# Vector terms in two buffers, and the row copy for VectorE's next product ahead of a turn of sums

## The chip, the core and the metric

The kernel runs on one core of a Trainium2 chip. A core has five engines, each with its own queue of instructions that it works off in order: TensorE (PE in the profile; its weight loads are PEld), VectorE (DVE), ScalarE (ACT), GpSimd (POOL) and SyncE (SP, which here only issues DMAs). Engines wait for each other by semaphores. The metric is the time of one execution in microseconds, the median of several runs.

## The reference

Two layers of message passing over a graph of 6250 nodes and 106,250 edges, on rows of 160 numbers (64 scalars, 32 vectors of 3 components). Each layer normalises its input, gathers the source node's row for each edge, forms messages and sums them by destination node. The change lies in the last part, the update of the second layer, which works node by node:

```
xs, xv = node_features[:, :64], node_features[:, 64:].reshape(n, 32, 3)
a0, a1 = agg[:, :64], agg[:, 64:].reshape(n, 32, 3)
u0 = einsum('nu,nv,uvw->nw', xs, a0, Wu_ss) * INV64 + einsum('nui,nvi,uvw->nw', xv, a1, Wu_vv) * c
u1 = einsum('nu,nvi,uvw->nwi', xs, a1, Wu_sv) * c2 + einsum('nui,nv,uvw->nwi', xv, a0, Wu_vs) * c2
return node_features + concat(u0 + xs @ Lu_s * INV8, u1 + einsum('nui,uw->nwi', xv, Lu_v) * INV_SQRT32)
```

## The kernel before

The edge stages take the first 2890 us or so and are the same in both kernels. The update stage (`update_stage`, L1264 on) follows. It takes the nodes in 50 blocks of 125 (`TB`), four to a chunk of 500 (`NB`), 13 chunks, the last with two blocks. A chunk has 24 steps (`OPS`), a block six of them (`PERIOD`).

Two threads of work are woven together by hand, step by step.

First, the product of both vector inputs (`Wu_vv`). In each step TensorE copies rows of the node's vectors to all partitions (`copy_rows`, L1486, into the PSUM tile `rep`, of which there is one). VectorE multiplies that by the turned sums (`product`, L1601, into one of three slots of `prod`), and TensorE sums the product into `total` (`contract`, L1495). Within a step TensorE's queue holds the copy for step g+1, the sum of step g, and then a fill.

Second, the fills. A block has four scalar fills (`scalar_matrix`, L1507), which ScalarE scales out (`y_terms`, L1429, 16 small instructions a fill), and two vector fills (`vector_matrix`, L1521), into one slot of PSUM (`ym[:, M_AT]`). VectorE multiplies a vector fill by the three components of a vector into three pieces of `terms` (`vector_terms`, L1570): pieces 0 to 2 (k = 0) from the first fill, read in steps 2 and 3 of the block, pieces 3 to 5 (k = 1) from the second, in step 5 and step 0 of the next block. The next vector fill waits until all three are done.

GpSimd then adds the two halves of `terms` for each component (`halve`, L1365): for components 0 and 1 into `half`, added once more into `quarter` (L1372), for component 2 into `whole`. After that it adds the scaled scalar terms (`y_half`, L1378). Once a chunk it also adds the second table of sums (L1355). VectorE reduces all these (`vec`, L1581; `y_sum`, L1589) in the next block. `terms` has one buffer: piece i of a block with k = 0 waits until GpSimd has read component i of the block before (semaphore `halved`).

The slot of the vector fills serves twice more. In steps 12, 15, 18 and 21 (`TURNS`) TensorE turns a quarter of the next chunk's sums in it (`turn_sums`, L1462), and ScalarE copies that out (`a_s`, `a_v`, L1411). In step 9 (`TOTAL_AT`) it turns `total` of the chunk before (`turn_total`, L1473), and VectorE adds it to `y_sum` (L1608). Both turns stand at the end of their step, behind the fill, and wait until VectorE has read the terms out of the slot.

Of the kernel before, what the change touches and what calls it, by code (L numbers as in the profile page):

```python
# [9 lines left out]
ALU = mybir.AluOpType  # L10
# [4 lines left out]
TE, TB = 128, 125  # L15
S, V = 64, 32
# [1246 lines left out]
def update_stage(nc, a, d, sb_in, ps_in, sems, u, ident, N):  # L1263


    q = sems("upd_", "loaded0 loaded1 sums0 sums1 chain a_wide turned a_t m y drained rep prod done "
                     "total_t total terms halved quartered reduced y_halved y_reduced summed out stored0 stored1")
    NB, OPS = 4, 24
    NC = NB * TB
    BLOCKS, CHUNKS = N // TB, -(-N // NC)  # L1270
# [6 lines left out]
    TURNS, TOTAL_AT, CLOSE_AT, WIDEN_AT = {12: 0, 15: 1, 18: 2, 21: 3}, 9, 10, 9  # L1277
    with ExitStack() as ctx:
# [4 lines left out]
        sums = sb_in(ctx, "sums_in", [TB, 2, TABLES, NB, C])  # L1283
        a_wide = sb_in(ctx, "a_wide", [TB, NB, 2 * S + 12 * V])
        prod = sb_in(ctx, "prod", [128, 3, NC])
        terms = sb_in(ctx, "terms", [TB, 3, V, 2, V])
        half, whole = sb_in(ctx, "half", [TB, V, V]), sb_in(ctx, "whole", [TB, V, V])
        quarter = sb_in(ctx, "quarter", [TB, QUARTERED, V, V // 2])
        y_terms, y_half = sb_in(ctx, "y_terms", [TB, 2, S, S]), sb_in(ctx, "y_half", [TB, S, S // 2])
# [11 lines left out]
        def blocks(c):  # L1301
            return min(NB, (N - NC * c) // TB)
# [10 lines left out]
        def all_loaded(engine, c):  # L1313
            if c > 0:
                engine.wait_ge(loaded[c % 2], CHUNK_LOADS * ((c - 1) // 2 + 1))
# [5 lines left out]
        with nc.Block() as block:  # L1321
            @block.sync
            def _(sp):
                def load_sums(c):
                    for k in range(TABLES):
                        for part in PARTS:
                            sp.dma_start(sums[part, c % 2, k, 0:blocks(c), :], rows(d["sums1"][k], c)[part]) \
                                .then_inc(sums_in[c % 2], 16)

                def load(c):  # L1330
                    load_chunk(sp, d, u, loaded[c % 2], c, blocks(c))

                load_sums(0)
                load_sums(1)
                load(1)
                for c in range(CHUNKS):
                    if c + 2 < CHUNKS:
                        sp.wait_ge(q["drained"], PAIRS * last_block(c))
                        sp.wait_ge(q["terms"], 6 * last_block(c))
                        load_sums(c + 2)  # L1340
                    sp.wait_ge(q["out"], c + 1)
                    sp.dma_start(rows(a["out"], c), result[:, c % 2, 0:blocks(c), :]).then_inc(stored[c % 2], 16)
                    if c + 2 < CHUNKS:
                        load(c + 2)
                sp.wait_ge(stored[0], 16 * (CHUNKS - CHUNKS // 2))
                sp.wait_ge(stored[1], 16 * (CHUNKS // 2))

            @block.gpsimd
            def _(pool):
                def add_tables(c):  # L1350
                    par, n = c % 2, blocks(c)
                    pool.wait_ge(sums_in[par], 32 * TABLES * (c // 2 + 1))
                    for k in range(1, TABLES):
                        pool.wait_ge(q["chain"], (TABLES - 1) * c + k - 1)
                        pool.tensor_tensor(sums[:, par, 0, 0:n, :], sums[:, par, 0, 0:n, :], sums[:, par, k, 0:n, :],  # L1355
                                           ALU.add).then_inc(q["chain"], 1)

                def halve(n, i):
                    k = 3 * n + i
                    to = half if i < QUARTERED else whole  # L1360
                    pool.wait_ge(q["terms"], 6 * n + 3 + i + 1)
                    pool.wait_ge(q["quartered"], QUARTERED * n + min(i, QUARTERED))
                    if n > 0 and i >= QUARTERED:
                        pool.wait_ge(q["reduced"], k - 2)
                    pool.tensor_tensor(to[:, :, :], terms[:, i, :, 0, :], terms[:, i, :, 1, :], ALU.add) \  # L1365
                        .then_inc(q["halved"], 1)
                    pool.wait_ge(q["halved"], k + 1)
                    if i >= QUARTERED:
                        return
                    if n > 0:  # L1370
                        pool.wait_ge(q["reduced"], k - 2)
                    pool.tensor_tensor(quarter[:, i, :, :], half[:, :, 0:V // 2], half[:, :, V // 2:V], ALU.add) \  # L1372
                        .then_inc(q["quartered"], 1)

                def halve_scalars(n):
                    pool.wait_ge(q["drained"], PAIRS * (n + 1))
                    pool.wait_ge(q["y_reduced"], n)
                    pool.tensor_tensor(y_half[:, :, :], y_terms[:, n % 2, :, 0:S // 2], y_terms[:, n % 2, :, S // 2:S],  # L1378
                                       ALU.add).then_inc(q["y_halved"], 1)

                for n in range(BLOCKS):
                    if n % NB == 0 and 0 < n // NB < CHUNKS - 1:
                        add_tables(n // NB + 1)
                    for i in range(3):
                        halve(n, i)
                    if n == 0 and CHUNKS > 1:
                        add_tables(1)
                    halve_scalars(n)
# [62 lines left out]
            def _(pe):  # L1451
# [24 lines left out]
                def copy_rows(g):  # L1476

                    c, h = divmod(g, OPS)
                    if c >= CHUNKS:
                        return  # L1480
                    i, k = divmod(h, 8)
                    n = TB * blocks(c)
                    if h == 0:
                        all_loaded(pe, c)
                    pe.wait_ge(q["prod"], g)
                    pe.matmul(rep[:, 0:n], sel_v[:, k, :], parts[:, c % 2, i, 0:n], start=True, stop=True) \  # L1486
                        .then_inc(q["rep"], 1)

                def contract(g):
                    c, h = divmod(g, OPS)  # L1490
                    n = TB * blocks(c)
                    if h == 0 and c >= 2:
                        pe.wait_ge(q["total_t"], c - 1)
                    pe.wait_ge(q["prod"], g + 1)
                    pe.matmul(total[totals(c), 0:n], w_vv[:, h % 8, :], prod[:, g % 3, 0:n], start=(h == 0),  # L1495
                              stop=(h == OPS - 1)).then_inc(q["done"], 1)
# [28 lines left out]
                for r in range(4):  # L1525
                    turn_sums(0, r, 0)
                copy_rows(0)
                fills, turns, closed = 0, 4, 0
                for c in range(CHUNKS):
                    for h in range(OPS):  # L1530
                        b, at = divmod(h, PERIOD)
                        copy_rows(OPS * c + h + 1)
                        contract(OPS * c + h)
                        if b < blocks(c):
                            kind, k = FILLS[at]
                            if kind == "y":
                                scalar_matrix(NB * c + b, k)
                            else:
                                vector_matrix(NB * c + b, k, turns, closed)
                                fills += 1  # L1540
                        if c > 0 and h == TOTAL_AT:
                            turn_total(c - 1, fills, turns)
                            closed += 1
                        if c + 1 < CHUNKS and h in TURNS:
                            turn_sums(c + 1, TURNS[h], fills)
                            turns += 1
# [3 lines left out]
            def _(dve):  # L1550
# [7 lines left out]
                def vector_terms(n, piece):  # L1558

                    c, b = divmod(n, NB)  # L1560
                    k, i = divmod(piece, 3)
                    if i == 0:
                        dve.wait_ge(q["m"], 2 * n + k + 1)
                    if k == 0 and n > 0:
                        dve.wait_ge(q["halved"], 3 * n + i - 2)
                    if k == 0 and i == 0:
                        all_loaded(dve, c)
                        dve.wait_ge(q["chain"], (TABLES - 1) * (c + 1))
                    source_i = (sums[:, c % 2, 0] if k == 0 else h_node[:, c % 2])[:, b, S + V * i:S + V * i + V]
                    dve.tensor_tensor(terms[:, i, :, k, :],  # L1570
                                      ym[0:TB, M_AT, :, :].rearrange("p h (w v) -> p (h w) v", v=V),
                                      spread(source_i, 1, V), ALU.mult).then_inc(q["terms"], 1)

# [52 lines left out]
                for c in range(CHUNKS):  # L1626
                    for h in range(OPS):
                        product(OPS * c + h + 1)
                        b, at = divmod(h, PERIOD)
                        n = NB * c + b  # L1630
# [93 lines left out]
```

## Time and profile before

| | us |
|---|---|
| median of 3 runs | 3810.89 |
| the three runs | 3799.52 to 3815.01 |
| the profiled execution | 3799.3 |
| its span | 3797.2 |
| busy over the whole span: PE, DVE, ACT, POOL | 3285.3, 2408.0, 1836.1, 2964.1 |
| mean of a chunk, 2970.70 to 3670.10 us | 69.94 |

The update stage fills the last quarter of the span: the page's 40 slices show VectorE at five to six tenths in the edge stages and at eight from slice 32 on. The page's chain that ended last has 0% on every line, as it can be followed back only to 3788.95 us, so the stage has to be read from its timelines and its waits.

How to read the rows below. A row of a table of stretches gives from:to, the length, then for PE, PEld, DVE, ACT and POOL the busy time and the number of instructions, then TensorE's granted clock (1.00 is full), the DMA engines' share and GB/s. A group by line gives line, engine, operation, out<-in with shapes and count, then busy time in us and mean ns of one, then the engine's idle time just ahead of them, with the releaser (an engine and tile; "issue" is idle time for which the profile shows no releaser). A row of a timeline gives start and duration in us, engine, line, operation, tiles, count, and in brackets the engine's idle time ahead of it. Instructions that follow each other without a gap overlap a little. A chunk is counted here from one product that opens it on VectorE to the next such.

### The profile page before, as it was taken

The numbers are of one execution on the slowest core, as the hardware profiler recorded it, in microseconds if no ns is written. First come the engines' busy times: TensorE is split into PE (matmuls) and PEld (weight loads), VectorE is DVE, ScalarE is ACT, GpSimd is POOL, SyncE is SP. The second block draws the span as 40 slices with busy tenths as digits, with TensorE's granted clock in tenths as the row PEclk, the third lists the DMA queues.
The fourth block names the chain that finished last, engine by engine and source line by source line (L and its number), as shares of the span: only waits on it lengthen the run. The fifth ranks groups of instructions, "written<-read, shape, count | busy, mean of one in ns | idle before, by whom it ended". The sixth has DMA issues, their size and how long they took to land. (4 is left out here: it accounts for less than half of the span.)

```text
span 3797.2 us, 72440 instructions
## 1 busy us (share of the span) xinstructions
PE 3285.3 (87%) x17542; PEld 2217.1 (58%) x17542; DVE 2408.0 (63%) x5803; ACT 1836.1 (48%) x6535; POOL 2964.1 (78%) x2003
## 2 busy tenths in 40 slices
PE   6888888888988998988989887989885898888987
PEld 4567777777767777776767776777662222222222
DVE  5466655565555555555555555565643888888888
ACT  4244433334333333434434343344334888888886
POOL 1458888888888888888888888888875888888887
PEclk9998777677787667777777777676856999999998
DMA  9446656566665655665566566665663111111110
GB/s 258 127 107 120 117 113 116 105 115 116 115 110 114 116 105 113 114 117 112 112 110 116 109 114 110 112 112 107 121 111 64 27 37 43 27 37 43 30 28 15
DMA packets 409888, 369.76 MB, mean 97 GB/s; under 512 B 72902, under 2 KB 364517, under 8 KB 409236
## 3 DMA queue, kind: packets, MB, share of 16 engines
q0 software_dynamic: 159552, 136.26, 25.7%
q1 hardware_dynamic: 246388, 216.53, 22.1%
q10 hardware_dynamic: 3552, 12.34, 0.9%
q8 instruction: 169, 2.77, 0.3%
q14 instruction: 227, 1.86, 0.2%
HBM read 238.50 MB, written 126.42 MB: 96 GB/s over the span
## 5 line engine op out<-in xcount | busy, mean ns | idle before, releaser
L768 POOL DMA_INDIRECT sums<-msg_late,idx_now x831 | 1355.8, 1631 | 269.6 <-issue 218.3
L756 POOL DMA_INDIRECT gathered<-table,src_i x831 | 848.2, 1021 | 357.3 <-issue 273.7
L1137 PEld LDWEIGHTS acc<-hot,msg 128*96 128x96 f32 (+1 forms) x6680 | 888.1, 211 | 180.6 <-issue 144.5
L1137 PE MATMUL acc<-hot,msg 128*96 128x64 f32 (+1 forms) x6680 | 933.0, 296 | 0.0
L1025 ACT ACTIVATE msg_late<-msg_ps 128x160 f32<-128x160 f32 x831 | 248.9, 300 | 1293.9 <-PE msg_ps L1163 1213.6
L1429 ACT ACTIVATE y_terms<-ym,sums_in 125x64 f32<-125x64 f32 x3200 | 680.2, 464 | 129.0 <-PE ym L1507 128.3
L822 DVE TENSOR_TENSOR msg<-w_ps,gathered 128x256 f32<-128x256 f32 x418 | 176.9, 423 | 836.3 <-DMA gathered<-table,src_i 525.4
L1163 PE MATMUL msg_ps<-window,turned_sb 80*128 80x160 f32 x1662 | 522.9, 405 | 71.9 <-ACT turned_sb L1031 48.6
L1156 PE MATMUL turned_ps<-same,hot_late 128*80 128x128 f32 x1662 | 402.7, 332 | 0.0
L1163 PEld LDWEIGHTS msg_ps<-window,turned_sb 80*128 80x128 f32 x1662 | 335.5, 247 | 100.3 <-ACT turned_sb L1031 72.6
L1113 PE MATMUL w_ps<-fc,hid 64*128 64x224 f32 x1672 | 345.1, 497 | 48.8 <-DVE msg L826 46.4
L1365 POOL TENSOR_TENSOR half<-terms 125x1024 f32<-125x1024 f32 x100 | 235.6, 2356 | 140.5 <-DVE terms L1570 133.3
L826 DVE TENSOR_TENSOR msg<-w_ps,gathered 128x288 f32<-128x288 f32 x836 | 339.0, 447 | 0.0
L1495 PE MATMUL total<-prod,w_vv 128*64 128x500 f32 (+1 forms) x624 | 335.1, 620 | 0.0
L1156 PEld LDWEIGHTS turned_ps<-same,hot_late 128*80 128x80 f32 x1662 | 315.3, 194 | 3.4
L1113 PEld LDWEIGHTS w_ps<-fc,hid 64*128 64x128 f32 x1672 | 159.3, 232 | 183.2 <-issue 175.3
L1601 DVE TENSOR_TENSOR prod<-rep,a_v 128x500 f32<-128x500 f32 (+1 forms) x312 | 203.3, 652 | 74.2 <-issue 56.6
L1031 ACT ACTIVATE turned_sb<-turned_ps 80x128 f32<-80x128 f32 x831 | 224.9, 271 | 34.2
L1378 POOL TENSOR_TENSOR y_half<-y_terms 125x2048 f32<-125x2048 f32 x50 | 226.1, 4521 | 3.8
L1507 PE MATMUL ym<-w_ss,hs_t_in 64*125 64x512 f32 x800 | 226.7, 644 | 0.7 <-ACT y_terms L1429 0.7
L1570 DVE TENSOR_TENSOR terms<-ym,sums_in 125x1024 f32<-125x1024 f32 x150 | 179.3, 1217 | 46.7 <-POOL whole L1365 38.7
L1016 ACT ACTIVATE sum_v<-acc 64x192 f32<-64x192 f32 x167 | 53.8, 322 | 303.5 <-PE acc L1137 302.9
(199 smaller groups left out, 4639.9 us busy)
## 6 DMA issues: line engine op xcount, KB each, us to landing
src_rows<-in_src SPq DMA_DIRECT2D x167, 320.0 KB
window<-maps SPq DMA_DIRECT2D x831, 50.0 KB
maps<-maps SPq DMA_DIRECT2D x50, 390.6 KB
es<-in_edge_t SPq DMA_DIRECT2D x84, 192.0 KB
gathered<-table,src_i POOLq DMA_INDIRECT x831
sums<-msg_late,idx_now POOLq DMA_INDIRECT x831
sums<-zeros ACTq DMA_DIRECT2D x24, 500.0 KB, 4.8
es<-in_edge_t SPq DMA_DIRECT2D x84, 128.0 KB
```

Of the source, the lines that this page charges most:

```text
L756: pool.indirect_dma_start(gathered[:, n % BT, :], None, d["table0"][:, :], bass.IndirectOffsetOnAxis(ap=e["src_i"][:, n:n + 1], axis=0)) \
L768: pool.indirect_dma_start(d["sums1"][t % TABLES][:, :], bass.IndirectOffsetOnAxis(ap=e["idx_now"][:, g % 3, k:k + 1], axis=0), msg_late[:, ...
L826: dve.tensor_tensor(msg[:, to + t, 2 * S:MSG].rearrange("p (i w c) -> p i w c", i=3, w=3), spread(w[0:TE, t, 2 * S:W5].rearrange("p (w c) ...
L1025: act.activation(msg_late[:, t % BT, :], msg_ps[0:TE, 0:C], ACT.Copy).then_inc(s["msg_out"], 1)
L1113: mm = pe.matmul(w[0:TE, t, 0:W5], hid[S * t:S * t + S, TE * p:TE * p + TE], b["fc2"][S * t:S * t + S, t, :], start=True, stop=True)
L1137: mm = pe.matmul(acc[0:m, c, :, ds(off, WIN)], msg[:, n % MSGS, col:col + m], hot[:, g % 2, k, 1:5, :], start=False, stop=(k == G - 1), sk ...
L1156: pe.matmul(turned_ps[0:rows, 0:TE], hot_late[:, g % 2, k, :, :].rearrange("p n k -> p (n k)"), same[:, g % 2, k, :], start=True, stop=Tru ...
L1163: pe.matmul(msg_ps[0:TE, 0:C], turned[:, t % 2, :], window[:, t % BT, :], start=True, stop=True) \
L1365: pool.tensor_tensor(to[:, :, :], terms[:, i, :, 0, :], terms[:, i, :, 1, :], ALU.add) \
L1429: last = act.activation(y_terms[:, n % 2, :, v], ym[0:TB, Y_AT[pair], k, S * j:S * j + S], ACT.Copy, scale=sums[:, c % 2, 0, b, v:v + 1])
L1495: pe.matmul(total[totals(c), 0:n], w_vv[:, h % 8, :], prod[:, g % 3, 0:n], start=(h == 0), stop=(h == OPS - 1)).then_inc(q["done"], 1)
L1507: mm = pe.matmul(ym[0:TB, Y_AT[pair], k, :], hs_t[S * k:S * k + S, c % 2, nodes], w_ss[S * k:S * k + S, YV * pair:YV * pair + YV, :].rearr ...
```

## The change

`terms` gets a second buffer, chosen by the parity of the block; VectorE's wait ahead of pieces 0 to 2 now is for the sums of two blocks before. And in the steps with a turn (9, 12, 15, 18, 21) `copy_rows` for the step after next is issued ahead of the turn, behind the fill, in place of behind it.

```
-        terms = sb_in(ctx, "terms", [TB, 3, V, 2, V])
+        terms = sb_in(ctx, "terms", [TB, 2, 3, V, 2, V])
...
-                    pool.tensor_tensor(to[:, :, :], terms[:, i, :, 0, :], terms[:, i, :, 1, :], ALU.add) \
+                    pool.tensor_tensor(to[:, :, :], terms[:, n % 2, i, :, 0, :], terms[:, n % 2, i, :, 1, :], ALU.add) \
...
-                fills, turns, closed = 0, 4, 0
+                fills, turns, closed, rows_ahead = 0, 4, 0, False
                 for c in range(CHUNKS):
                     for h in range(OPS):
                         b, at = divmod(h, PERIOD)
-                        copy_rows(OPS * c + h + 1)
+                        if not rows_ahead:
+                            copy_rows(OPS * c + h + 1)
                         contract(OPS * c + h)
...
+                        rows_ahead = (c > 0 and h == TOTAL_AT) or (c + 1 < CHUNKS and h in TURNS)
+                        if rows_ahead:
+                            copy_rows(OPS * c + h + 2)
                         if c > 0 and h == TOTAL_AT:
                             turn_total(c - 1, fills, turns)
...
-                    if k == 0 and n > 0:
-                        dve.wait_ge(q["halved"], 3 * n + i - 2)
+                    if k == 0 and n > 1:
+                        dve.wait_ge(q["halved"], 3 * (n - 1) + i - 2)
...
-                    dve.tensor_tensor(terms[:, i, :, k, :],
+                    dve.tensor_tensor(terms[:, n % 2, i, :, k, :],
```

On TensorE, at step 12 of the first chunk (a turn of sums, `ym<-ident,a_wide`, with the row copy `rep`, the product's sum `total` and the next vector fill `ym<-w_sv`):

```order
 L1495 MATMUL total<-prod,w_vv 64x500
 L1507 MATMUL ym<-w_ss,hs_t_in 125x512 x2
+L1486 MATMUL rep<-parts_in,sel_v 128x500
 L1462 MATMUL ym<-ident,a_wide 128x125 x4
-L1486 MATMUL rep<-parts_in,sel_v 128x500
 L1495 MATMUL total<-prod,w_vv 64x500
 L1521 MATMUL ym<-w_sv,hs_t_in 125x512 x2
```

The row copy moved from behind the four transposes of the turn to ahead of them; the sum and the vector fill keep their places.

On TensorE, at step 9 of the second chunk (the turn of `total`, `ym<-ident,total_t`, ahead of the vector fill `ym<-w_vs`):

```order
 L1495 MATMUL total<-prod,w_vv 64x500
 L1507 MATMUL ym<-w_ss,hs_t_in 125x512 x2
+L1486 MATMUL rep<-parts_in,sel_v 128x500
 L1473 MATMUL ym<-ident,total_t 125x64 x4
-L1486 MATMUL rep<-parts_in,sel_v 128x500
 L1495 MATMUL total<-prod,w_vv 64x500
 L1521 MATMUL ym<-w_vs,a_s 125x512 x2
```

Here too only the row copy moved. The 60 such places (48 turns of sums, 12 of the total) are all that changes in TensorE's order; VectorE, GpSimd, ScalarE and SyncE keep theirs.

## Rows read from the trace of the kernel before

**Rows 1.** Busy time by stretch: ten chunks, one, the twelfth; two of ten us.
```profile
2970.70:3670.10 699.40, 619.56 (x1881) 166.97 (x1881) 616.21 (x672) 586.88 (x2662) 596.43 (x260) 0.96 0.14 36
3179.80:3250.10 70.30, 62.38 (x189) 16.78 (x189) 61.57 (x68) 58.74 (x268) 59.67 (x26) 0.95 0.14 36
3670.10:3737.40 67.30, 60.29 (x181) 15.52 (x181) 61.52 (x69) 56.66 (x267) 58.06 (x26) 0.97 0.08 22
3200.00:3210.00 10.00, 6.52 (x20) 1.46 (x18) 7.24 (x8) 9.21 (x47) 9.49 (x6) 1.00 0.00 0
3210.00:3220.00 10.00, 9.16 (x21) 2.78 (x21) 8.01 (x12) 3.89 (x15) 5.25 (x2) 0.66 0.19 45
```

**Rows 2.** Groups by line, in the update stage.
```profile
L1365 POOL TENSOR_TENSOR half<-terms 125x1024 f32<-125x1024 f32 x100 | 235.6, 2356 | 140.5 <-DVE terms L1570 133.3
...
L1601 DVE TENSOR_TENSOR prod<-rep,a_v 128x500 f32<-128x500 f32 (+1 forms) x312 | 203.3, 652 | 74.2 <-issue 56.6 <-PE rep L1486 16.6
L1570 DVE TENSOR_TENSOR terms<-ym,sums_in 125x1024 f32<-125x1024 f32 x150 | 179.3, 1217 | 46.7 <-POOL whole L1365 38.7 <-POOL half L1365 7.4
...
L1581 DVE TENSOR_REDUCE vec<-whole 125x32 f32<-125x1024 f32 x50 | 60.4, 1209 | 1.8 <-POOL whole L1365 1.8
```

**Rows 3.** VectorE's timeline in one chunk.
```profile
3191.77 1.23 DVE L1570 TENSOR_TENSOR terms<-ym,sums_in 125x1024 f32<-125x1024 f32 x1 [0.97 <-POOL whole L1365]
...
3205.70 1.23 DVE L1570 TENSOR_TENSOR terms<-ym,sums_in 125x1024 f32<-125x1024 f32 x1 [0.75 <-POOL half L1365]
...
3209.52 1.23 DVE L1570 TENSOR_TENSOR terms<-ym,sums_in 125x1024 f32<-125x1024 f32 x1 [2.01 <-POOL whole L1365]
...
3212.54 0.68 DVE L1601 TENSOR_TENSOR prod<-rep,a_v 128x500 f32<-128x500 f32 x1 [1.20 <-issue]
3213.13 0.41 DVE L1608 TENSOR_TENSOR y_sum<-y_sum,ym 125x256 f32<-125x256 f32 x1
...
3214.06 1.21 DVE L1581 TENSOR_REDUCE vec<-whole 125x32 f32<-125x1024 f32 x1
...
3216.93 0.68 DVE L1601 TENSOR_TENSOR prod<-rep,a_v 128x500 f32<-128x500 f32 x1 [0.79 <-issue]
...
3231.17 0.68 DVE L1601 TENSOR_TENSOR prod<-rep,a_v 128x500 f32<-128x500 f32 x1 [0.42 <-issue]
```

**Rows 4.** TensorE's timeline: turn of the total, then a turn of sums.
```profile
3210.84 1.07 PE L1473 MATMUL ym<-ident,total_t 64*125 64x64 f32 x4 [4.33 <-issue]
3211.84 0.60 PE L1486 MATMUL rep<-parts_in,sel_v 96*128 96x500 bf16 x1
...
3216.24 0.60 PE L1486 MATMUL rep<-parts_in,sel_v 96*128 96x500 bf16 x1
...
3230.22 0.65 PE L1462 MATMUL ym<-ident,a_wide 125*128 125x125 f32 x4 [0.95 <-DVE terms L1570]
3230.70 0.38 PE L1486 MATMUL rep<-parts_in,sel_v 96*128 96x500 bf16 x1
...
3233.05 0.38 PE L1486 MATMUL rep<-parts_in,sel_v 96*128 96x500 bf16 x1
```

**Rows 5.** GpSimd's timeline in the same chunk.
```profile
3181.67 2.36 POOL L1365 TENSOR_TENSOR half<-terms 125x1024 f32<-125x1024 f32 x1 [1.89 <-DVE terms L1570]
...
3196.26 3.22 POOL L1355 TENSOR_TENSOR sums_in<-sums_in 125x640 f32<-125x640 f32 x2
3199.43 2.37 POOL L1365 TENSOR_TENSOR half<-terms 125x1024 f32<-125x1024 f32 x1
...
3207.16 2.32 POOL L1365 TENSOR_TENSOR whole<-terms 125x1024 f32<-125x1024 f32 x1
...
3218.82 2.36 POOL L1365 TENSOR_TENSOR half<-terms 125x1024 f32<-125x1024 f32 x1 [4.75 <-DVE terms L1570]
```

**Rows 6.** VectorE near the end of the span.
```profile
3786.33 2.29 DVE L1589 TENSOR_REDUCE y_sum<-y_half 125x64 f32<-125x2048 f32 x1 [0.70 <-POOL y_half L1378]
```

**Rows 7.** GpSimd's waits in the update stage: us in total, times, longest.
```profile
POOL half L1365 <- DVE terms L1570: 133.3, 38, 35.2
```

## The prediction

> **What bounds the kernel now.** I read the busy shares of stretches first. The change touches only the update stage, and there no engine is full: in the ten full chunks from 2970.70 to 3670.10 us, VectorE is busy 616.2 of 699.4 us, GpSimd 596.4 and ScalarE 586.9 [rows 1]. So a chunk (24 steps, four blocks of 125 nodes) takes 69.9 us on the mean, with some 8 us in which each of the three stands still. Which wait ends last has to be read from the chain around VectorE. The groups by line name its waits [rows 2]: 74.2 us ahead of the product (L1601), 16.6 of them behind the row copy in the first steps of the stage and 56.6 put down to no releaser, and 46.7 us ahead of the terms (L1570), all for GpSimd's sum. GpSimd in turn idles 140.5 us ahead of `half` (133.3 for VectorE's terms). The two wait for each other, each where the other has just waited: a ring, not a bound.
>
> The timelines of one chunk, 3179.8 to 3250.1 us, show the ring. VectorE waits 0.97, 0.75 and 2.01 us with `terms` in hand, until GpSimd has read the only buffer [rows 3]. The last of these comes just ahead of TensorE's turn of the sums of `total`, which stands in the slot that those terms read. TensorE has idled 4.33 us by 3210.84 [rows 4], and after that its clock is 0.66 in the mean of ten microseconds, against 1.00 in the ten before [rows 1]: part of that time runs at the lower of its two levels (1.2 GHz instead of 2.4). One step, from row copy to row copy, takes 4.40 us there (3211.84 to 3216.24) and 2.35 at full clock (3230.70 to 3233.05) [rows 4]. VectorE pays with 1.20 and another 0.79 us [rows 3]. GpSimd then idles 4.75 us [rows 5]. At the other four turns of a chunk the row copy for VectorE's next product stands behind the turn: one starts at 3230.22, the copy at 3230.70, the product at 3231.17 after 0.42 us idle [rows 3, 4]. In all VectorE is idle 70.30 - 61.57 = 8.73 us of this chunk [rows 1]; less the five waits named, 3.0 us are left, nearly all of it at these four turns. The whole timeline of the chunk has 12 idle places.
>
> **The change, part by part.** No instruction is added or removed, no DMA moves, and ScalarE, SyncE and GpSimd keep their order.
>
> Second buffer: the 3.73 us a chunk for GpSimd go, since a write now waits for the sums of two blocks before, a whole block's time (14.6 us) earlier. Turn of the total: TensorE's last fill ends 4.33 us ahead of 3210.84, near 3206.5; the piece of terms that it waits for would now follow without the three waits, so TensorE idles under 1 us in place of 4.33. The gap of 0.95 us at 3230.22 has a step of 2.35 right behind it [rows 4], so I take the full clock there: the 0.79 goes, and the 1.20 also, since the copy now precedes the turn. Cost of the earlier copy: it waits for a product that VectorE runs ahead of the very terms that the turn waits for, so it delays no turn. The four other turns: their 3.0 us a chunk go, but what is late next is the following copy. It stands behind the turn (0.48), the product's sum and a fill (a step less its copy, which takes 0.38 and overlaps a little: 2.35 - 0.31 = 2.04, the 0.31 an estimate), and needs another 0.47 until the product can start: 3.0 us after the terms end. VectorE has 0.6 of product and 2.2 of reduction meanwhile, or a product and three reductions (0.6 + 0.6 + 0.6 + 1.1). So 0 to 0.3 us of wait come back at each turn: bounds 0 and the old 3.0 / 4 = 0.75, I take 0.2.
>
> Each idle place also costs the overlap of 0.09 us that back-to-back instructions on VectorE have (a product of 0.68 is followed after 0.59: 3212.54 to 3213.13). VectorE's floor is thus 61.57 - 12 x 0.09 = 60.5 us a chunk.
>
> GpSimd becomes the nearest engine. From half to half it takes 3196.26 - 3181.67 = 14.59 us a block, with its waits on its own results, and 3.17 us more for adding the tables (3196.26 to 3199.43) [rows 5]: 4 x 14.59 + 3.17 = 61.5 a chunk. TensorE takes 24 x 2.35 + 4 x 0.48 + about 0.5 (half of the 1.00 of the slow turn) = 58.8 at full clock; ScalarE is busy 58.7 [rows 1].
>
> Now the chunk followed through. VectorE gains 0.97 + 0.75 + 2.01 + 1.20, and four overlaps, 5.3 us by the reduction of `whole` at 3214.06 [rows 3]; that would put it at 3208.8. But GpSimd, which did not idle since 3181.67 and so gains nothing yet, ends that `whole` at 3207.16 + 2.32 = 3209.48 [rows 5]: a new wait of 0.7 us. With the 0.79 gone too, VectorE is 5.4 us early at its next terms, and GpSimd goes on at once, 4.75 us early. From there on both run side by side. A chunk takes 61.5 if GpSimd never waits, and 60.5 + 0.7 + 4 x 0.2 + 5 x 0.09 = 62.5 by VectorE. I take 62.5.
>
> The sum against the profiled execution (3799.3 us, span 3797.2): ten chunks x (69.94 - 62.5) = 74. First chunk: its 16.6 us of idle behind the row copy fill the stage and stay, the rest of its waits is like the others', less a part that the late start of GpSimd keeps; I take 6. Chunk 11: 67.3 - 62.5 = 5. The last chunk has two blocks; it ends through GpSimd's last `y_half`, for which the reduction at 3786.33 waits [rows 6], so it can gain only what GpSimd idles, about 3. In all 88 us, 3711 like for like. Ceiling: GpSimd's waits behind terms, without the longest, which fills the stage (35.2), are 133.3 - 35.2 = 98 us [rows 7], so nothing under 3701.
>
> The median of the runs lies 11.6 us over the profiled execution (3810.89; the three span 3799.52 to 3815.01). In the same ratio the new median is 3811 - 89 = 3722. That is my number.
>
> **A rule against it.** VectorE and GpSimd will now run beside each other nearly all the time. In the trace GpSimd's sum of 1024 columns takes 2.32 us at 3207.16, while VectorE idles, and 2.36 in the mean of a hundred [rows 2, 5]. The Trainium skill (GPSIMD Engine Reference, "Key points") says that GpSimd shares its SBUF interfaces with VectorE, with contention for instructions with two SBUF inputs. By the page the overlap has a price; by the rows it is 0.04 us in 2.36, some 1 us over the stage, and the sum stays.
>
> **Rivals.** (1) TensorE and ScalarE close the ring. ScalarE has only 62.5 - 58.7 = 3.8 us a chunk to spare [rows 1], and it copies the turned slot out in its order, between two lots of 16 scalings. The next fill waits for that copy, the next row copy for the fill. If the copies come up to 1 us later at four turns, a chunk takes about 65.5: ten x 4.4 + 8 = 52 us gained, about 3758. Against it: the shift moves ScalarE's supply as much as its demand.
> (2) The wait only moves. The 3.7 us come back in full at the reductions (L1581), behind the same GpSimd sums, which in the whole stage cost only 1.8 us today [rows 2]. Then only the gaps at the products go, 4.9 us a chunk less the small returns: about 12 x 4.2 = 50, 3760. Against it: the 4.75 us idle on GpSimd cannot stay when VectorE arrives earlier.
> (3) GpSimd never waits again: 98 us, 3712 for the median.
> (4) Slower: TensorE's clock. Denser VectorE means many short TensorE gaps in place of one long one; if these gaps cost clock, each slow step takes 4.40 - 2.35 = 2.05 us more. TensorE decides from (69.9 - 58.8) / 2.05 = 5.4 slow steps a chunk on; with 7, a chunk takes 73.2, 12 x 3.3 = 40 us slower, 3851. Against it: behind the gap of 0.95 us the step stays at 2.35. The skill (TensorE: Matmul & The Clock Gate, "A second HAM failure mode: psum-queue depth-cycling") tells of such a kernel, whose short idles made the clock swing; no stretch of this trace with short gaps alone shows it, and it would give this rival's time.
>
> **How the numbers follow.** Forecast (3708 to 3736) 0.70; (1) 0.13; (2) 0.07; (3) 0.07; (4) 0.02; 0.01 for nothing. The range 3704 to 3752 leaves out most of (1), (2) and (4). A difference under 0.5% (19 us) can't be told from none: faster 0.96, same 0.02, slower 0.02.
>
> **What would show it.** No wait of terms for `half` or `whole`; one wait of the `vec` reduction for `whole` of about 0.7 us a chunk; the product's idle down from 74 us to about 30, mostly in the first steps; no gap of 4 us before the turn of the total, and the clock at 1.00 through the chunk; chunks of 62 to 63 us. Clock dips that stay, or `ym` fills waiting for ScalarE's copies, would make it wrong.

## The result and the profile after

The changed kernel takes 3764.07 us in the median of 4 runs (3761.54 to 3768.55), against 3809.19 for the kernel before: ratio 0.9886, interval 0.9866 to 0.9905. That is 45 us faster, where 88 were forecast; 3764 lies above the range. The profiled execution takes 3768.55 us, its span 3766.5. The edge stages, which are the same in both kernels, end between 2889 and 2912 us in the traces of this document, so two traces are compared by the update stage alone, from VectorE's first add of the tables of sums to the end of the span: 902.8 us before, 863.7 in the changed kernel, 39 less.

Busy time by stretch of the changed kernel: its ten full chunks, and two stretches of ten microseconds around the end of step 10. Columns as in [rows 1].

```profile
2972.60:3642.80 670.20, 618.20 (x1881) 166.47 (x1881) 643.87 (x671) 586.59 (x2663) 597.63 (x261) 0.96 0.14 38
3195.00:3205.00 10.00, 9.01 (x30) 2.56 (x28) 9.32 (x11) 9.49 (x46) 9.49 (x6) 1.00 0.00 0
3205.00:3215.00 10.00, 6.32 (x15) 1.62 (x15) 8.91 (x8) 4.80 (x20) 7.15 (x4) 0.72 0.33 91
```

A chunk takes 67.0 us, against 69.9 before and 62.5 forecast. GpSimd and ScalarE are as busy as before (597.6 and 586.6 us). VectorE is busier: 643.9 us in place of 616.2 [rows 1], 2.8 us more a chunk, though no instruction was added.

Groups by line, update stage, of the changed kernel (L1605 is L1601 of before, L1574 is L1570, L1585 is L1581, L1621 is L1617).

```profile
L1365 POOL TENSOR_TENSOR half<-terms 125x1024 f32<-125x1024 f32 x100 | 235.4, 2354 | 100.6 <-DVE terms L1574 93.4
...
L1605 DVE TENSOR_TENSOR prod<-rep,a_v 128x500 f32<-128x500 f32 (+1 forms) x312 | 202.8, 650 | 41.5 <-issue 20.9 <-PE rep L1486 18.8
L1574 DVE TENSOR_TENSOR terms<-ym,sums_in 125x1024 f32<-125x1024 f32 x150 | 177.8, 1212 | 0.0
...
L1585 DVE TENSOR_REDUCE vec<-whole 125x32 f32<-125x1024 f32 x50 | 60.5, 1210 | 9.3 <-POOL whole L1365 9.2
...
L1621 DVE TENSOR_TENSOR result<-kept_in,vec 125x384 f32<-125x384 f32 (+1 forms) x13 | 47.2, 3627 | 0.0
```

The waits went where they should. Terms wait for nothing (46.7 us before), the product's idle fell from 74.2 to 41.5, and the reduction of `whole` waits 9.3 in place of 1.8 [rows 2]. What is new stands in the last row: 13 adds `result<-kept_in,vec` took 47.2 us. Twelve of them have 384 columns and take 3.9 us on the mean; in the kernel before, the longest of the same instructions took 0.67.

The timeline of the changed kernel around one of them:

```profile
3203.97 1.22 DVE L1585 TENSOR_REDUCE vec<-whole 125x32 f32<-125x1024 f32 x1 [0.68 <-POOL whole L1365]
3204.01 4.51 POOL L1378 TENSOR_TENSOR y_half<-y_terms 125x2048 f32<-125x2048 f32 x1
...
3205.10 3.96 DVE L1621 TENSOR_TENSOR result<-kept_in,vec 125x384 f32<-125x384 f32 x1
...
3208.94 0.40 DVE L1625 TENSOR_TENSOR result<-kept_in,y_sum 125x256 f32<-125x256 f32 x1
3209.27 0.67 DVE L1605 TENSOR_TENSOR prod<-rep,a_v 128x500 f32<-128x500 f32 x1
...
3209.99 0.10 PEld L1486 LDWEIGHTS rep<-parts_in,sel_v 96*128 96x128 bf16 x1 [4.50 <-DVE prod L1605]
...
3211.15 2.34 POOL L1365 TENSOR_TENSOR half<-terms 125x1024 f32<-125x1024 f32 x1 [2.62 <-DVE terms L1574]
```

The add starts 1.1 us into GpSimd's `y_half` and ends 0.54 us behind it (3204.01 + 4.51 = 3208.52, against 3209.06). Meanwhile TensorE, which has nothing left to do without VectorE's product, idles 3.68 us, and its next step starts at the lower clock: the mean over 3205 to 3215 us is 0.72, as the 0.66 in [rows 1]. GpSimd waits 2.62 us for the next terms. The gap of 4.33 us before the turn of the total [rows 4] is gone; another of nearly its length stands two steps later.

### The profile page after: what moved, and what is told of

Read it like the earlier page. It is cut to its first block and busy times, and to the rows that moved or that the text cites. A ratio compares the mean times of both kernels' runs of the same rounds, so it can differ in the third digit from the quotient of the medians.

```text
span 3766.5 us, 72273 instructions
## 1 busy us (share of the span) xinstructions
PE 3245.3 (86%) x17375; PEld 2216.9 (59%) x17542; DVE 2441.2 (65%) x5803; ACT 1833.3 (49%) x6535; POOL 2968.4 (79%) x2003
## 5 line engine op out<-in xcount | busy, mean ns | idle before, releaser
L1365 POOL TENSOR_TENSOR half<-terms 125x1024 f32<-125x1024 f32 x100 | 235.4, 2354 | 100.6 <-DVE terms L1574 93.4
L1605 DVE TENSOR_TENSOR prod<-rep,a_v 128x500 f32<-128x500 f32 (+1 forms) x312 | 202.8, 650 | 41.5 <-issue 20.9
L1486 PEld LDWEIGHTS rep<-parts_in,sel_v 96*128 96x128 bf16 x312 | 30.1, 97 | 298.9 <-DVE prod L1605 186.8
```

What stands on the lines that cost most here:

```text
L1365: pool.tensor_tensor(to[:, :, :], terms[:, n % 2, i, :, 0, :], terms[:, n % 2, i, :, 1, :], ALU.add) \
```

## The experiments

Three theories: L (the lock), an instruction of VectorE with two SBUF inputs can't run while an instruction of GpSimd that reads SBUF runs, so that it is caught and counts as busy until the other ends; A, the larger `terms` moved the operands to addresses at which the add is slow; C, the time is lost on TensorE, by its clock. Ratios are to the runs of the kernel before on the same chip.

**The add moved in the kernel before (e5).** One buffer, copies behind the turns; only `result<-kept_in,vec` stands elsewhere.

```
+                        if h == CLOSE_AT - 1 and c > 0:
+                            close_vectors(c - 1)       # result <- kept_in + vec
                         if after:
                             if at == 3:
                                 reduce(n - 1, 0)
```

> The kernel before, one buffer and copies behind the turns, with only result<-kept_in,vec moved ahead, behind the third piece of terms of step 9, where GpSimd starts y_half (4.5 us). Theory L: the add starts about 1.1 us into y_half and ends 0.5 us behind its end: about 3.9 us in place of 0.67, though nothing else of the change is in. Chunk: 3.9 - 0.67 = 3.2 longer, less the 1.2 us that VectorE idles there anyway: 2 us, 25 us on the whole, 3830 to 3840. Rival A (addresses) and C (TensorE): the add takes 0.67 as before, time 3800 to 3810.

Measured: 3840.11 us, ratio 1.0082 (1.006 to 1.0104). Timeline of e5:

```profile
3077.47 1.22 DVE L1570 TENSOR_TENSOR terms<-ym,sums_in 125x1024 f32<-125x1024 f32 x1 [2.02 <-POOL whole L1365]
3077.52 4.50 POOL L1378 TENSOR_TENSOR y_half<-y_terms 125x2048 f32<-125x2048 f32 x1
...
3078.61 3.93 DVE L1617 TENSOR_TENSOR result<-kept_in,vec 125x384 f32<-125x384 f32 x1
```

The add takes 3.93 us and again ends 0.52 us behind `y_half`, with the operands where they were and with none of the change in. A falls, and moving this one add costs 32 us here.

**The adds ahead of the reduction of `whole` (e3).**

```
                             if at == 4:
                                 reduce(n - 1, 1)
+                                if h == CLOSE_AT and c > 0:
+                                    close_all(c - 1)
                                 reduce(n - 1, 2)
...
-                        if h == CLOSE_AT and c > 0:
-                            close_all(c - 1)
```

> The changed kernel, with the two adds of result in step 10 issued ahead of the reduction of whole instead of behind it; all operands and addresses the same. Theory L: the first add now meets GpSimd's whole, which ends within some 0.7 us, while VectorE would wait for that sum anyway: it takes 1.2 to 1.6 us instead of 3.9, and y_half starts later by up to 1 us. The TensorE gap of 3.7 us goes with it. Chunk 62.5 to 63.5, time 3720 to 3735 (some 35 us under the changed kernel). Rival C: no difference from the changed kernel, 3764. Rival A: the add still takes 3.9 us, 3764.

Measured: 3776.97 us, ratio 0.9928 (0.9908 to 0.9948), 13 us worse than the change. Timeline of e3:

```profile
3058.61 2.36 POOL L1365 TENSOR_TENSOR whole<-terms 125x1024 f32<-125x1024 f32 x1
...
3060.23 1.30 DVE L1621 TENSOR_TENSOR result<-kept_in,vec 125x384 f32<-125x384 f32 x1
...
3061.05 4.74 POOL L1378 TENSOR_TENSOR y_half<-y_terms 125x2048 f32<-125x2048 f32 x1
...
3061.40 4.69 DVE L1625 TENSOR_TENSOR result<-kept_in,y_sum 125x256 f32<-125x256 f32 x1
...
3067.86 0.60 PE L1486 MATMUL rep<-parts_in,sel_v 96*128 96x500 bf16 x1 [4.53 <-DVE prod L1605]
```

All three expectations missed the time, but the rows speak for L twice over. The first add now meets `whole`, ends 0.56 us behind it (3060.97) and takes 1.30 us. `y_half`, next in GpSimd's queue, starts while that add is still running and is 0.2 us longer than its usual 4.52. The second, short add is recorded 0.35 us behind the start of `y_half` and ends 0.3 us after it: 4.69 us for 256 columns. So it goes in 11 of the 12 chunks; in the other the first add meets `y_half` and takes 4.51. What I had not seen is that GpSimd's next instruction gets between two such adds in a row.

**One add given to GpSimd, or made one-input (e4, e6).** e6 leaves out the kept rows of the vector part.

```
# e4, on GpSimd, behind halve_scalars of a chunk's second block
+                    pool.tensor_tensor(by_component(result[:, par, 0:n, S:C]), kept[...], vec[...], ALU.add)
# e6, on VectorE, in place of the add of kept and vec
+                    dve.tensor_reduce(by_component(result[:, par, 0:n, S:C]), vec[...].unsqueeze(4), AX.X, ALU.add)
```

> The changed kernel, with result<-kept_in,vec given to GpSimd, behind its y_half of the second block. Theory L: no instruction of VectorE with two SBUF inputs but the short one (0.4 us, result<-kept_in,y_sum) is left near y_half; that one can still be stretched if it meets y_half, by up to 3 us. GpSimd has about 1 us more a chunk. If the short one is stretched too, the time stays at 3760; if not, chunk 63.5 and 3735. Rival C: 3764. Rival A: the add is slow on GpSimd too.

> The changed kernel, with the add of kept_in and vec replaced by a reduction over an axis of one element of vec alone: one SBUF input, same place, same output; it leaves out the kept rows of the vector part. Theory L: an instruction with one SBUF input does not wait for GpSimd: it takes 0.5 to 0.8 us beside y_half. The short add behind it (result<-kept_in,y_sum, two SBUF inputs, 0.4 us before) then meets y_half itself, some 1.7 us into it, and takes about 3.3 us: so the time stays near 3760. If the short add isn't stretched, 3725. Rival A: the reduction is slow. Rival C: both short, time 3764.

Measured: e4 3761.91 us, ratio 0.9885 (0.9867 to 0.9903); e6 3758.78, 0.9873 (0.9849 to 0.9896). Timeline of e6:

```profile
3063.96 4.50 POOL L1378 TENSOR_TENSOR y_half<-y_terms 125x2048 f32<-125x2048 f32 x1
...
3065.05 0.68 DVE L1621 TENSOR_REDUCE result<-vec 125x384 f32<-125x384 f32 x1
...
3065.60 3.13 DVE L1624 TENSOR_TENSOR result<-kept_in,y_sum 125x256 f32<-125x256 f32 x1
```

With one SBUF input the same 384 columns take 0.68 us beside `y_half`. The short add behind it is caught instead, and ends 0.27 us after `y_half`. In e4 the same holds:

```profile
3067.16 4.50 POOL L1379 TENSOR_TENSOR y_half<-y_terms 125x2048 f32<-125x2048 f32 x1
...
3068.25 3.69 DVE L1635 TENSOR_TENSOR result<-kept_in,y_sum 125x256 f32<-125x256 f32 x1
```

**Both made one-input (e8): the forecast without the lock.** This kernel leaves out all the kept rows.

```
+                    dve.tensor_reduce(by_component(result[:, par, 0:n, S:C]), vec[...].unsqueeze(4), AX.X, ALU.add)
...
+                    dve.tensor_reduce(result[:, par, 0:n, 0:S], y_sum[:, par, 0:n, :].unsqueeze(3), AX.X, ALU.add)
```

> The changed kernel, with both adds of result replaced by reductions over one element, of vec and of y_sum alone, in the same places: it leaves out the kept rows. Theory L: neither waits for GpSimd (0.68 and about 0.45 us), and the rest runs as the prediction had it: chunk 62.5, time 3722, all twelve new waits of the vec reduction at 0.7 us. Rival P: chunk 65 or more, 3750 or more, though no add is stretched.

Measured: 3722.52 us, ratio 0.9782 (0.9752 to 0.9812). Timeline and ten chunks of e8:

```profile
3069.14 1.22 DVE L1585 TENSOR_REDUCE vec<-whole 125x32 f32<-125x1024 f32 x1 [0.72 <-POOL whole L1365]
3069.18 4.52 POOL L1378 TENSOR_TENSOR y_half<-y_terms 125x2048 f32<-125x2048 f32 x1
...
3070.27 0.68 DVE L1621 TENSOR_REDUCE result<-vec 125x384 f32<-125x384 f32 x1
...
3070.82 0.40 DVE L1624 TENSOR_REDUCE result<-y_sum 125x256 f32<-125x256 f32 x1
...
3071.86 0.38 PE L1486 MATMUL rep<-parts_in,sel_v 96*128 96x500 bf16 x1 [0.41 <-DVE prod L1605]
```

```profile
2976.10:3606.50 630.40, 600.17 (x1881) 161.57 (x1880) 610.62 (x670) 588.01 (x2662) 597.48 (x261) 1.00 0.15 40
```

Nothing is stretched, TensorE's gap before that copy is 0.41 us, its clock is 1.00 throughout, and a chunk takes 63.0 us. C falls as a cause of its own: with the stretch and the gap behind it gone, no step is slow.

**Both on GpSimd (e7), and the same in the kernel before (e9).** The edit of e4, with the short add moved along.

> The changed kernel, with both adds of result (kept_in + vec, kept_in + y_sum) on GpSimd, behind y_half of a chunk's second block. Theory L: no instruction of VectorE with two SBUF inputs is left in the steps, so none is stretched; TensorE's gap of 3.7 us goes and with it the slow step. GpSimd has 61.5 + 1.0 + 0.8 = 63.3 us a chunk and becomes the bound: chunk 63.3 to 64, time 3735 (28 us under the changed kernel). Rival P (the sum of the prediction was wrong by more than the two adds: the ring of waits between TensorE, ScalarE and VectorE holds a chunk at 65 or more): 3755 or more, with no stretched add.

> The kernel before (one buffer, copies behind the turns), with both adds of result on GpSimd as in e7. Theory L: no add was stretched there, so only VectorE's 0.95 us a chunk is saved, and GpSimd, which idles 8 us a chunk, takes it up: 3795 to 3809, 0 to 12 us under before. So e7 minus this one is what the change is worth where no add can be stretched: about 65 us. Rival: if the adds on GpSimd by themselves bring 30 us or more here, e7's gain over the changed kernel is not the lock's.

Measured: e7 3727.53 us, ratio 0.9794 (0.9765 to 0.9823); e9 3807.52, 1.0002 (0.9983 to 1.0022). Ten chunks of e7:

```profile
2979.80:3612.20 632.40, 600.25 (x1881) 161.98 (x1882) 602.79 (x651) 586.70 (x2663) 611.17 (x281) 1.00 0.16 40
```

A chunk takes 63.2 us. e7 computes the whole reference and is the fastest kernel that does: 37 us under the changed one. In the kernel before the same move is worth nothing, so it is the stretch that it removes. The change is worth 80 us where no add can be caught, and 45 where it can; I had expected 65 for the first. In the chunks of e7 GpSimd no longer waits for terms at all and is busy for 61.1 us of the 63.2.

**Kept rows through PSUM (e10).** TensorE adds the kept rows to the turned total, VectorE adds `y_sum` to that.

```
+                        pe.matmul(turned[...], total_t[...], ident[at, at], start=True, stop=False)
+                        mm = pe.matmul(turned[...], ident[0:TB, 0:TB], kept[:, c % 2, b, 0:S], start=False, stop=True)
```

> The changed kernel, with the scalar part of result taken out of PSUM: TensorE adds the kept rows to the turned total (four more matmuls of 64 columns a chunk, about 0.5 us), VectorE adds y_sum to that in one instruction with one SBUF input, and GpSimd adds kept_in and vec. Theory L: nothing is stretched, VectorE has 0.9 us less and GpSimd 1.0 us more a chunk (62.5): chunk 62.5 to 63.3, time 3728, at or under e7. Rival P: 3750 or more.

Measured: 3747.28 us, ratio 0.9857 (0.9828 to 0.9886). I had expected 3728. No add is stretched, but the longer turn is on VectorE's way, as its row shows:

```profile
3064.68 4.51 POOL L1379 TENSOR_TENSOR y_half<-y_terms 125x2048 f32<-125x2048 f32 x1
...
3065.06 0.42 DVE L1630 TENSOR_TENSOR result<-y_sum,ym 125x256 f32<-125x256 f32 x1 [2.06 <-PE ym L1489]
```

VectorE waits 2.06 us for it, 26.1 us in all 12 chunks. A block's part of the turn, two products of the total and two of the kept rows, takes 0.7 us, so the whole turn takes 3.1 us against 0.6 in the changed kernel; I had counted 0.5 us more. The row also settles a rival that e6 and e8 leave, since they changed the operation together with its inputs: this is an add (TENSOR_TENSOR) like the caught ones, of 256 columns, but with one input in PSUM, and it takes 0.42 us in the middle of `y_half`.

**Each part alone (e1, e2).** e1 has the second buffer only, e2 the earlier row copies only.

> Only the second buffer of terms; the row copies stay behind the turns. Theory L (VectorE's add of two SBUF operands, result<-kept_in,vec, can't run while a GpSimd instruction that reads SBUF runs): VectorE is early as in the changed kernel, so the add meets y_half and takes 3 us or more in 12 chunks (0.67 before). Chunk: 69.9 - 3.7 (terms) - 0.8 (no slow clock ahead of it) + about 2.5 (stretch less the 1.2 us of idle that brings it nearer to the end of y_half) = about 68, time some 20 us under before, 3785 to 3795. Rival C (the missing 43 us are lost on TensorE: its clock falls as before, behind a gap that only moved): the add stays near 0.7 us and the chunk at 66 or so, 3765. Rival A (the add is slow because the larger terms moved its operands to other SBUF addresses): the add is slow here as well, but would be so wherever it stands.

> Only the row copies ahead of the turns; terms keeps one buffer. Theory L: the three waits of terms for GpSimd stay (3.7 us a chunk), so VectorE comes to the add only about 1.2 us earlier than before, when y_half is within 0.3 us of its end: the add takes 0.7 to 1.0 us. Chunk: 69.9 - 1.2 - 2.2 (turns) = about 66.5, time 3770. TensorE's gap of 4.3 us before the turn of the total stays, with a slow step behind it. Rival A: as terms has its old size, the add takes 0.67. Rival C expects the same time here, so this run does not separate L and C; it prices the copies alone.

Measured: e1 3779.03 us, ratio 0.9934 (0.9914 to 0.9955), its twelve adds 3.82 us on the mean; e2 3797.87, 0.9979 (0.9962 to 0.9996), its adds 0.70. The add is caught where VectorE is early, and the buffer alone does that; e1 came out 6 us under the range expected. In the twelfth chunk of e1 VectorE is less early, and the add, started 2.3 us into `y_half`, is shorter by just that:

```profile
3682.94 4.51 POOL L1378 TENSOR_TENSOR y_half<-y_terms 125x2048 f32<-125x2048 f32 x1
...
3685.20 2.79 DVE L1617 TENSOR_TENSOR result<-kept_in,vec 125x384 f32<-125x384 f32 x1
```

e2 was expected at 3770: the gaps that the copies take away come back as waits of terms for GpSimd, 61.8 us in place of the 46.1 before [rows 2]. Waits of VectorE in e2 (us in total, times, longest):

```profile
DVE terms L1574 <- POOL whole L1365: 54.3, 48, 2.1
...
DVE terms L1574 <- POOL half L1365: 7.5, 11, 0.8
```

## Why the prediction was wrong

**The step that failed** is "A rule against it". It said that VectorE and GpSimd would run beside each other nearly all the time, cited the Trainium skill (GPSIMD Engine Reference, "Key points") for a contention of VectorE's instructions with two SBUF inputs, and then priced it at 0.04 us in each of GpSimd's sums, some 1 us over the stage. That price came from sums that run beside products and terms, and those read one operand from PSUM. The instructions that the rule names are others: the adds of `result`, which read two SBUF tiles. The walk through the chunk had both numbers at hand: the reduction of `whole` moved to 3209.5, so the add behind it to 3210.6, and GpSimd's `y_half` ran to 3214.06. The sum had no term for the add, since in the kernel before it always came after `y_half`. The Trainium skill (SBUF — State Buffer, "SBUF: two separate sides") has the rule in the form that the runs show: the pair of ports is an exclusive lock for a whole instruction, and the loser fully blocks. The rows agree: in the changed kernel, e1, e3, e4, e5 and e6 every caught add ends 0.5 to 0.6 us (384 columns) or 0.3 us (256) after GpSimd's instruction does, whether it started 0.5 us into `y_half` (once in e3), 1.1 (most) or 2.3 (once in e1). The price is 12 x (3.90 - 0.67) = 39 us on VectorE. With what follows on TensorE and GpSimd, e8 against the changed kernel gives 42 by the medians and 48 by the update stage of the two traces.

**What held.** The waits of terms went; the reduction of `whole` waits 0.7 us a chunk; the turn of the total no longer waits 4 us; nothing of the earlier copies delays a turn. With the adds freed, the sum comes out: the update stage of e8 takes 815.5 us, 87.3 less than before, where the sum had 88. Its terms are a little off and cancel: 69 us in the ten full chunks (74 forecast, as a chunk is 63.0 and not 62.5), 8.5 in the first chunk (6), 6.0 in the twelfth (5), 3.5 in the last (3). That e8's median of 3722.5 meets the 3722 so closely is luck beyond that: against the kernel before on its own chip it gained 84 us, not the 89 of the forecast.

**The rivals.** (1), ScalarE and TensorE closing the ring, did not occur: a chunk of 63 leaves ScalarE only 4 us and needs no more. (2) put the loss on VectorE's reductions; the time fitted (3760), the mechanism not: their wait is 9.3 us. (3), GpSimd never waiting again, did not occur in the changed kernel, where GpSimd still waits 93.4 us for terms, 35.9 of them in the longest wait, but it did in e7, where that one wait (34.3) is all that is left. (4) saw the clock; it does not fall for the short gaps, since in e8 it stays at 1.00. "The clock at 1.00 through the chunk" was wrong in the changed kernel, as a consequence of the stretch.

**The range** was set by the ring of waits alone. The adds and `y_half` never meet in the trace of before, so their price had no bound in the sum; the bound from rows would have been the length of `y_half`, 4.5 us in 12 chunks, 54 us, and would have put the upper end near 3776. That a VectorE instruction can be held up like this did stand in that trace, at its start, far from the update stage:

```profile
31.13 10.77 POOL L339 MEMSET agg_t<- 96x6314 f32 x2
...
39.26 2.67 DVE L365 TENSOR_SCALAR var<-mv 125x5 f32<-125x5 f32 x1
```

This small instruction runs ten times and takes 0.17 us in eight of them; here it takes 2.67 and ends 0.03 us behind GpSimd's, and once more it takes 0.90 and ends 0.03 us behind another. It has another form than the adds (one tile in, beside an instruction of GpSimd that only writes), and no run here tests that case.

## What to carry to other kernels

When a change makes an engine early, list what it will newly run beside, not only what it will wait for. On VectorE look for the instructions with two SBUF inputs, and on GpSimd for the long sums of SBUF tiles: in these runs the first never finished inside the second. Either give them to GpSimd (e7), or see that one input comes from PSUM, if bringing it there costs nothing on the way (in e10 it did), or that there is just one. And search the trace of before for instructions that take several times their usual length. A short instruction is no safer: 0.4 us of work took 4.7.

## What the runs showed of the hardware

The lock holds by the instruction, and it seems to work both ways: GpSimd's `y_half` took 4.74 to 4.77 us in the eleven chunks of e3 in which an add of VectorE was still running as it started, and 4.5 elsewhere. VectorE's reductions with one SBUF input took 0.68 and 0.40 us beside `y_half` (e8), and products and terms with one input in PSUM took the same time beside GpSimd as alone (0.67 and 1.21 us). Nor does the lock hold against everything that GpSimd runs: in the edge stages of the kernel before, VectorE's `hot_late<-hot_late,attr`, which reads two SBUF tiles, ran 167 times, nearly always beside GpSimd's indirect DMA instructions, and took 0.75 us in the median and 0.82 at most. The records show no wait for the lock: the instruction counts as busy, and only its duration gives it away. TensorE's clock does not follow the gap alone: of the 11 gaps of over 3 us before a row copy in the changed kernel, 8 were followed by a slow copy (0.60 us in place of 0.39), in e6 only 4 of 10, while none of the 20 gaps of 0.4 to 1 us in e8 was. What decides between them stays open.
